# The last batch of a fused decoder block: the place of the product's low part and of the third batch's transposes in steps 2 and 3

### Which function is being tuned?

```python
x = x + attn(layernorm(x), wq, wk, wv, wo)                  # 16 heads of 128, rope, 4 key groups, top-4 chunk mask, softmax
x = x + xattn(ctx, ctx, masks, layernorm(x), Wq, bq, Wk, bk)   # softmax(scores * layernorm(x) + mask)
x = x + ffn(layernorm(x), weight, scale, expert_masks, router_w)   # top-1 of 32 experts, ternary weights
```

### What does the change do?

Two blocks are moved in the last batch. On VectorE, in step 2, the third batch's residual and row statistics go behind the subtraction for the product's low part and the chunk sums. On TensorE, in step 3 (`AT_LOGITS`), the transposes of the third batch's normalised rows go behind the weighing. No operation is added or taken away.

```diff
@@ VectorE, body
                     reciprocals(v, l)
-                    if last and l == 2:
-                        post_dve(b - 1, 4)
-                        second_stats(b - 1)
                     if not (first and l == 0):
                         ot_lo(v - 1)
                     if "K" in USES[l] and not (last and l >= 6):
                         chunk_sums((l // 2 + 1) % NG, rope(b, l, "K"))
+                    if last and l == 2:
+                        post_dve(b - 1, 4)
+                        second_stats(b - 1)
@@ TensorE, body
                         output(v - 2, (l - 2) % STEPS)
-                    if last and l == AT_LOGITS:
-                        pe.wait_ge(x2_normed, b)
-                        pe.wait_ge(proj_read_by_act, use(b, 4, "K") - 1)
-                        pe.wait_ge(proj_read_by_dve, dve_seen(use(b, 4, "K"), b, 4, "K"))
-                        transposes(post, proj[:, bank(4, "K"), :]).then_inc(x2T_in_bank, 1)
                     if not (first and l == 0):
...
                         weigh(v - 1, ((l - 1) % STEPS) // 2)
                     if last and l == AT_LOGITS:
+                        pe.wait_ge(x2_normed, b)
+                        pe.wait_ge(proj_read_by_act, use(b, 4, "K") - 1)
+                        pe.wait_ge(proj_read_by_dve, dve_seen(use(b, 4, "K"), b, 4, "K"))
+                        transposes(post, proj[:, bank(4, "K"), :]).then_inc(x2T_in_bank, 1)
                         pe.wait_ge(x2T_ready, b)
                         token_logits(proj[:, bank(4, "K"), :])
```

### What does the profiler show before the change?

One profiled execution on the slowest core, in us unless ns is written; L12 is line 12 of the kernel. 1 busy time (PEld: TensorE's weight loads), 2 busy tenths in 40 slices (PEclk: granted clock), 3 DMA queues, 4 the chain that ended last, 5 costly groups with the idle time before them and its releaser, 6 DMA issues.

```text
span 342.7 us, 7209 instructions
## 1 busy us (share of the span) xinstructions
PE 306.6 (89%) x2183; PEld 267.4 (78%) x2184; DVE 232.5 (68%) x874; ACT 226.7 (66%) x618; POOL 189.5 (55%) x196
## 2 busy tenths in 40 slices
PE   8898899999999989999998999999599976688991
PEld 3576789889889978988888889888498866467880
DVE  3577667855457778667667885758768739898142
ACT  2778999797867887886888697868558664120000
POOL 6566575785647856636687465645526870112062
PEclk9999999999999999999999999999789999789996
DMA  8994024426000000000000000000001220002020
GB/s 239 377 381 92 2 44 81 75 54 123 0 2 0 4 0 2 1 0 0 0 0 0 0 0 2 0 3 2 0 2 47 77 69 0 3 0 65 2 92 31
DMA packets 6252, 16.01 MB, mean 47 GB/s; under 512 B 784, under 2 KB 3024, under 8 KB 6224
## 3 DMA queue, kind: packets, MB, share of 16 engines
q0 software_dynamic: 2192, 7.28, 9.0%
q1 hardware_dynamic: 3728, 7.90, 6.6%
q10 hardware_dynamic: 304, 0.49, 0.5%
HBM read 17.73 MB, written 2.13 MB: 58 GB/s over the span
## 4 chain that ended last, share of the span: by engine, by line
PE 54%; DVE 17%; ACT 14%; issue 10%; DMA 2%; DVEq 1%; POOL 1%; SPq 0%; ACTq 0%
PE banks L1145 9%; PE banks L1180 8%; PE banks L1162 6%; PE banks L1422 4%; ACT pp L495 4%; PE banks L1191 4%; PE banks L1181 4%; PE banks L1151 3%; PE banks L1160 3%; PE banks L1365 3%; PE banks L1171 3%; ACT qs L451 3%; DMA experts<-in_wq_dram 2%; PE banks L1138 2%; ACT oT_hi L444 2%
## 5 line engine op out<-in xcount | busy, mean ns | idle before, releaser
L322 POOL TENSOR_TENSOR qs<-qs,tab_sb 128x512 f32<-128x512 f32 (+1 forms) x48 | 54.1, 1126 | 44.4 <-ACT qs L451 44.4
L1180 PE MATMUL banks<-pp,values 128*128 128x256 f32 x128 | 41.5, 407 | 7.0 <-ACT pp L495 5.6
L325 POOL TENSOR_TENSOR qs<-qs 128x512 f32<-128x512 f32 x32 | 41.6, 1300 | 10.4 <-DVE qs L587 6.5
L450 ACT ACTIVATE qs<-banks 64x512 f32<-64x512 f32 (+1 forms) x48 | 25.2, 524 | 28.8 <-PE banks L1145 25.1
L1162 PE MATMUL banks<-kt,qs 128*128 128x264 f32 x128 | 42.5, 414 | 0.0
L1191 PE MATMUL banks<-w_hi,oT_hi 128*128 128x256 f32 x128 | 38.4, 300 | 2.5 <-DVE oT_lo L587 2.5
L382 POOL TENSOR_TENSOR experts<-experts,tern_h 128x512 f16<-128x512 f16 (+1 forms) x32 | 38.8, 1216 | 1.8 <-DVE tern_h L699 1.8
L1191 PE MATMUL banks<-w_hi,oT_lo 128*128 128x256 f32 x128 | 35.7, 279 | 0.0
L1191 PE MATMUL banks<-w_lo,oT_hi 128*128 128x256 f32 x128 | 35.7, 279 | 0.0
L587 DVE TENSOR_TENSOR oT_lo<-banks,oT_hi 128x512 fp32r<-128x512 f32 x32 | 22.1, 690 | 16.1 <-ACT oT_hi L444 16.1
L521 ACT ACTIVATE pp<-pp,small 128x256 f32<-128x256 f32 x64 | 32.2, 503 | 0.0
(11 more groups left out here) (224 smaller groups left out, 871.0 us busy)
## 6 DMA issues: line engine op xcount, KB each, us to landing
experts<-in_masks_dram POOLq DMA_DIRECT2D x8, 512.0 KB, 6.6
experts<-in_wq_dram SPq DMA_DIRECT2D x4, 512.0 KB, 13.1
xscore<-scratch_rows SPq DMA_DIRECT2D x4, 264.0 KB, 4.0
experts<-in_wo_dram SPq DMA_DIRECT2D x2, 512.0 KB, 12.7
spill<-in_wo_dram SPq DMA_DIRECT2D x2, 512.0 KB, 12.0
rows<-in_x_dram SPq DMA_DIRECT2D x1, 768.0 KB, 13.7
experts<-in_wk_dram SPq DMA_DIRECT2D x1, 512.0 KB, 4.6
tab_sb<-in_tables_dram SPq DMA_DIRECT2D x1, 512.0 KB, 8.6
```

Source lines behind the costliest of these rows:

```text
L322: nc.gpsimd.tensor_tensor(sw, sw, (sin_sb if width == 1 else sinq_sb)[:, :].unsqueeze(1).to_broadcast([P, width, S]), ALU.mult).then_inc(s ...
L325: nc.gpsimd.tensor_tensor(dst, dst, sw, ALU.add).then_inc(rotation_done, 1)
L1180: mm(ot[:, h * S:(h + 1) * S], values[:, 0, g * D:(g + 1) * D], pT[:, h, 0:S], start=True, stop=False)
```

### How long did it take before?

| | us |
|---|---|
| median of 3 runs | 344.36 |
| profiled execution, its own time | 345.17 |
| profiled execution, span | 342.7 |
| TensorE busy in it | 306.6 (89%) |
| VectorE busy in it | 232.5 (68%) |
| ScalarE busy in it | 226.7 (66%) |
| GpSimd busy in it | 189.5 (55%) |

### What was expected?

The prediction took step 3 of the last batch to be bound by a chain from VectorE to TensorE: 2.5 us gained at the logits less 0.6 for the clock gives 1.9, so 342.4 us, range 341.0 to 344.0.

### Did it help?

The kernel now needs 2.3% more time.

The changed kernel takes 352.48 us (median of 4 runs, 350.62 to 352.81), the kernel before 343.74 us on the same chip (342.88 to 344.75): a ratio of 1.0227 with a 95% interval of 1.0176 to 1.0278. By the medians it is slower by 8.7 us. The ratios in this document come from all fast executions of both kernels, those within 1.5% of their kernel's fastest, and so aren't the quotients of the medians.

The account below looks back on a forecast made before the run.

Parts of the forecast that it names:

- TensorE waits for the low part, and output and weighing would move into that wait: Step 3, last batch: output products idle 2.49 us for VectorE's low part; output and weighing (2.56 us) would run in that stretch.
- The low part fits into time that VectorE loses anyway, and the normalised rows come 0.5 us earlier: VectorE: the 0.66 us low part fits partly into a residual operation's 1.17 us, mostly standing still; normalised rows at 246.1.
- The logits start 2.5 us earlier: TensorE, step 3: only ScalarE's 0.60 us copy remains between transposes and logits, which start at about 247.5 instead of 250.06.
- The clock falls once more, later, for 0.6 us: TensorE: a gap some 2.6 us long behind the weighing lowers the clock over logits and step 4's scores, costing 0.6 us.
- the way to the other side: Low clock through all of step 4's scores and projections: about 3 us, ending at 345.5 us; slower by over 0.5%: 0.05.
- The rest reaches the end: After step 4: the remaining 1.9 us gain reaches the kernel's end, since later steps and the sort wait for step 4.

### Why was the prediction wrong?

The prediction was 342.4 us, a gain of about 1.9; the changed kernel took 352.5 against 343.7. The main cause of the loss is TensorE's clock: the change gathers TensorE's waiting into one gap of 3.32 us directly ahead of the transposes, and what stands behind it runs at half the clock: the logits and the scores of step 4 in both traces of the changed kernel, and in the slower one most of the projections too, where scores and projections took 6.7 us instead of 4.0. By the last batch's row statistics this stretch and what followed from it had cost 4.4 of the 7.7 us by which the slower trace is longer than that of the kernel before, and 1.7 of 3.2 us in the other. With products of zeros in that gap and in two more, at the start and in step 6, and all else as in the changed kernel, the time was 343.6 us against 344.5 before (ratio 0.9993, 12 runs, none over 346.8), while the changed kernel without them took 350.0 beside the same runs. How the gain from the three gaps divides between them isn't settled: with only the gap ahead of the transposes filled, two runs took 342.5 and 342.8 us and two 350.8 and 351.0, and the kernel before was not run with its own gaps filled.

Point by point:

- *TensorE waits for the low part, and output and weighing would move into that wait.* Right: the output products followed the transposed probabilities at once, and the weighing began at 243.76 us, 4.9 us ahead of the transposes.
- *The low part fits into time that VectorE loses anyway, and the normalised rows come 0.5 us earlier.* Half right. The residual's two-element operation took 0.16 us instead of 1.17, and the softmax of step 3 did start 0.5 us earlier (244.61 less the 1.65 us by which this trace was already late, against 243.47). But that put the whole normalisation of the rows beside a part of GpSimd's rotation (246.83 to 248.10), and it took 1.66 us instead of 0.75; the transposes came 0.4 us later than before, not 0.5 earlier.
- *The logits start 2.5 us earlier.* They started 1.3 us earlier in both traces of the changed kernel: the missing time is the later rows, and ScalarE's copy with the waits around it, 1.80 us from the start of the transposes to the logits where I took 1.4 (246.1 to 247.5).
- *The clock falls once more, later, for 0.6 us.* This is the step that failed. The fall was foreseen, and its price was mis-sized: from the logits' start to the scores of step 5 a lead of 1.29 us became a lag of 1.79 us in one trace and of 0.64 us in the other (0.52, and this trace was 0.12 us early at the scores ahead of step 3), so the term measured 3.1 and 1.9 us. The gap itself was 3.32 us where 2.6 had been expected. In the kernel before the low clock lay over the end of the output, the transposes, the weighing and most of the logits, with a wait of 1.18 us for VectorE among them; now it lies over the logits and then over scores and, in one trace, projections without a pause, 4.0 us of work at the full clock. The prediction named just this as the way to the other side, at 3 us, and gave a slower kernel a chance of 0.05.
- *The rest reaches the end.* Wrong as well, for losses: they grow on the way. The lost time moved VectorE against GpSimd, and in step 5 a cast and a scaling stood still beside GpSimd's work (1.94 and 1.24 us for 0.16 and 0.29); in the other trace only the scaling did (1.40 us). With the three gaps filled both were back at 0.17 and 0.29 us. There the lead did travel on, 2.5 us at the last batch's statistics, and was lost only at the last expert products.

Two more parts of the 7.7 us between the two traces are no part of this chain: 1.65 us were lost at the start, at instructions that the change doesn't touch (granted clock 0.72 against 1.00 between 10 and 15 us), and 1.7 us at the head of the last expert products. The start was at the full clock in a second trace of the changed kernel, which ran 347.9 us, still 3.4 us above the kernel before. The late stretch of low clock stood in that trace too (1.7 us), in the trace with only the weighing moved and in the one with three gaps filled, but not in the traces of the kernel before, of the low part alone and of the one gap filled. Whether it comes oftener because of the change is left open.

Of the two halves, the weighing ahead of the transposes alone took 345.0 us (ratio 1.0009), with the logits 1.1 us earlier. The low part alone gained nothing: 4.70 us of gap ahead of the transposes, and logits at 250.2 us as before (250.1). It lost nothing either in its trace, as the low clock ended with the weighing: in these traces the longer gap was not the dearer one; the dearer one had the scores of step 4 at the low clock behind it.

### What carries over to other kernels?

Filling TensorE's waits with work from further down leaves the wait itself in one piece, and what stands behind that piece may run at half the clock: before moving work, ask which products will follow the gap, and whether they bound the stage. Price a fall of the clock by the whole run of products that can follow the gap, not by its first ones: here 1.9 and 3.1 us in two traces, for a term put at 0.6. And a delay isn't only passed on: check which short VectorE operations it slides beside GpSimd's long ones (here up to 1.8 us for one).

### What was unexpected in the hardware?

Short operations of VectorE stood still until a GpSimd elementwise operation ended: a cast of 128x5 that takes 0.16 us alone took 1.94 in the changed kernel and ended at 274.32 us, the first part of GpSimd's rotation at 274.29. The Trainium skill ("SBUF — State Buffer", section "Who interferes with whom") says that VectorE in a two-port mode, which casts and scalings can enter, contends with GpSimd for a shared pair of ports: whoever issues first holds it for its whole instruction, and the other is fully blocked. The second trace of the changed kernel agrees: the scaling of the mask began 0.05 us behind a part of the rotation and took 1.40 us instead of 0.29, about as long as that part (1.29). The cast agrees only in part, as it began 0.61 us before the rotation. VectorE's combination of the masks at 274.24, which began 0.19 us ahead of the rotation's second part, was not held (0.68 us in both kernels), and that part took 1.61 us where it took 1.27 before.

The same instructions at the start ran at a clock of 0.72 in one trace of the changed kernel and at the full clock in the other, and the runs of this one kernel lie between 347.8 and 352.8 us. The Trainium skill ("TensorE: Matmul & The Clock Gate", section "What's actually happening") says that the window by which the clock's monitor goes is free-running and isn't reset when a kernel starts. The two traces agree with that: their low stretches start at different places of the same program.
